# A graph attention layer on one core: four neighbouring rows to a partition, and outputs stored in place by SyncE

## The chip, the core and the metric

The kernel runs on one core of one Trainium2 chip. The metric is the time of one execution on the device in microseconds, the median of several runs. Lower is better.

## What is computed

One graph attention layer on 8,192 nodes with 256 features, four heads of 64. The adjacency matrix is 8,192 x 8,192 int32 with about four ones in a row (256 MB, almost all of what is read).

```python
h = jnp.maximum(_layernorm(x, axis=-1), 0.0)
support = (h @ weight).reshape(-1, H, D).transpose(1, 0, 2)
f1 = jnp.einsum('hnd,hd->hn', support, weight_u[..., 0])[:, None, :]
f2 = jnp.einsum('hnd,hd->hn', support, weight_v[..., 0])[:, :, None]
masked = jax.nn.leaky_relu(f1 + f2, 0.2) * adj
mask = masked != 0
e = jnp.where(mask, jnp.exp(masked - m), 0)          # m: maximum over the row's neighbours
attn = e / e.sum(axis=2, keepdims=True)              # 0 where a row has no neighbour
out = jnp.einsum('hnm,hmd->hnd', attn, support).transpose(1, 0, 2).reshape(-1, H * D)
return x + out + bias + h @ proj_w.T + proj_b
```

## The kernel before, in words

A tile is 128 rows of the matrix, one to a partition; there are 64. A tile of adjacency is loaded by SyncE (SP) in four units of 1 MB (128 rows of 8 KB) into a ring of six buffers, `adj_raw` (L306). SP waits, ahead of each load, until PE has used the unit that was six earlier.

PE packs a unit (`pack_unit`, L377): matmuls with powers of two as weights turn eight columns into the bits of one number, so that a tile becomes 1,024 words to a row in PSUM. DVE picks the 16 largest words of a row (`pick_words`, L721), and `split_words` makes column numbers of them.

**Dense stage**, loop over 16 groups of four tiles. SP loads x (L299), DVE normalises it, PE transposes and projects it (L348, L358), ACT copies the results to `stage` (L514) and stores one half to a table in HBM, `support_table` (L531). POOL adds up `base` = x + bias + projection (L646, L650; semaphore `s_based`). Between these PE packs tiles 1 to 16.

**Sparse stage**, loop over 34 groups of attention: 30 of two tiles and the last four of one tile. In a loop turn g, DVE, PE and ACT work through a fixed order on three groups. DVE lists the first five neighbours of group g + 1 (`list_own`, L776), and ACT computes distances for it (`distances`, L548). For group g, a one-hot matrix (L791) brings the remaining neighbours ("spill") into a further slot (PE `edge_records`, L415; DVE `list_spill`, L799). POOL gathers the neighbours' rows from the table, six indirect DMAs to a tile (L657), into one of three ring slots of `att`, which ACT has cleared before (L539). For group g - 1 come scores (L817), `row_scores` on PE (L422), shift and exponent (L572), and `weigh` (L865). For group g - 2 PE sums the weighted rows (`aggregate`, L438), and DVE writes `out_tile` = sum x 1/denominator + base (`output`, L877); ACT stores it, one tile at a time (`store_out`, L579, four buffers). In the same turns PE packs two tiles and one tile by turns, and DVE picks them, until all 64 are done.

At the hand-over between the two stages DVE waits for `s_based` (L881) before `list_own(0)`, and ACT waits for the landing of the table stores and for `s_based` (L582 to L586), clears the three ring slots and then computes `distances(0)`.

SP has one queue for x and adjacency loads in program order; at its end it waits for the stores (L326). A last branch, a dense computation for inputs with too many neighbours, is not taken with these data: `flag` stays 0.

Of the kernel before, what the change touches and what calls it, by code (L numbers as in the profile page):

```python
# [44 lines left out]
def gat_kernel(nc, x, adj, weight, weight_u, weight_v, bias, proj_wT, proj_b, out):  # L45
# [32 lines left out]
    with ExitStack() as ctx:  # L78
# [16 lines left out]
        spilled = sb("spilled", [P, TILES], BF16)  # L95
        out_tile = sb("out_tile", [P, 4, HF])

# [9 lines left out]
        assert 2 * XN + SN <= WIDE  # L107
        uv_tmp = out_tile[:].rearrange("p (q c) d -> p q c d", q=2)

# [79 lines left out]
        def buffer_of(t):  # L189
# [47 lines left out]
        s_out = sem("out_ready")  # L237
        s_stored = [sem(f"out_stored{b}") for b in range(4)]

# [16 lines left out]
        d_acc = sem("dense_accumulated")  # L256
        d_tail = sem("dense_tail_chain")
        d_out = sem("dense_out_ready")
        d_stored = sem("dense_out_stored")
# [5 lines left out]

        dn_adj = adj_raw[:, 0:UNITS].rearrange("p u s e -> p (u s e)")
        dn_adjf = att[:, 0:P]
        dn_diag, dn_s, dn_zero, dn_e, dn_eT = (
            att[:, P + q * H * P:P + (q + 1) * H * P].rearrange("p (h m) -> p h m", h=H) for q in range(5))
        dn_rest = att[:, P + 5 * H * P:]  # L270
        dn_acc = dn_rest[:, 0:HF]
# [12 lines left out]
        adj_rows = adj.rearrange("(t p) m -> t p m", p=P)  # L284
        table_rows = table[:, 0:HF].rearrange("(t p) d -> t p d", p=P)

# [6 lines left out]
        @block.sync  # L293
        def _(sp):
            def load_x(g):
                if g >= 2:
                    sp.wait_ge(s_xhat, LOAD * (g - 1))
                    sp.wait_ge(s_basev, LOAD * (g - 1))
                sp.dma_start(x_in[:, g % 2], x_v[g]).then_inc(s_x_in[g % 2], 16)  # L299

            def load_adj(t):
                for u in range(UNITS):
                    n = UNITS * t + u
                    if n >= HELD:
# [24 lines left out]
            with sp.If(sp.value_load(flag[0:1, 0:1], min_val=0, max_val=1) > 0):  # L329
                with sp.Fori(0, TILES) as i:  # L330
                    sp.wait_ge(d_init, i + 1)
                    sp.dma_start(dn_adj, adj_rows[i]).then_inc(d_adj_in, 16)
                    with sp.Fori(0, TILES) as c:
                        sp.wait_ge(d_acc, TILES * i + c + i + 1)
                        sp.dma_start(dn_sup, table_rows[c]).then_inc(d_sup_in, 16)
                    sp.wait_ge(d_out, i + 1)
                    sp.dma_start(out_v[i], out_tile[:, 0, :]).then_inc(d_stored, 16)
                sp.wait_ge(d_stored, 16 * TILES)
# [3 lines left out]
        def _(pe):  # L342
# [133 lines left out]
            with pe.If(pe.value_load(flag[0:1, 0:1], min_val=0, max_val=1) > 0):  # L476
# [3 lines left out]

                with pe.Fori(0, TILES) as i:
                    with pe.Fori(0, TILES) as c:
                        spread_f1(2 * TILES * i + c)
# [15 lines left out]
        def _(act):  # L499
# [19 lines left out]
            for g in range(LOADS):  # L519
# [66 lines left out]
            act.wait_ge(s_based, TILES)  # L586
            for g in range(RING):
                clear(g)
            distances(0)
            for g in range(G + 2):  # L590
                if g < G:
                    record_edges(g)
                if 0 < g <= G:
                    exponential(g - 1)
                if RING <= g + 1 < G:
                    clear(g + 1)
                if g >= 2:
                    store_out(g - 2)
                if g + 1 < G:
# [3 lines left out]
            with act.If(act.value_load(flag[0:1, 0:1], min_val=0, max_val=1) > 0):  # L603
                with act.Fori(0, TILES * TILES) as n:
                    act.wait_ge(d_shift, n + 1)
                    nc.scalar.activation(dn_e, dn_s, ACT.Exp).then_inc(d_exp, 1)
                    act.wait_ge(d_expT, n + 1)
                    nc.scalar.activation(dn_eT, ps_eT, ACT.Copy).then_inc(d_expT_sb, 1)

# [69 lines left out]
        def _(dve):  # L679
# [188 lines left out]
            def output(g, b):  # L868
# [56 lines left out]
            with dve.If(dve.value_load(flag[0:1, 0:1], min_val=0, max_val=1) > 0):  # L925
                LINKS = [8, 8]

                def dense_scores(i, c, second, link):
                    n = 2 * TILES * i + TILES * second + c
                    v.tensor_copy(dn_adjf, dn_adj[:, bass.ds(c * P, P)])  # L930
                    v.tensor_tensor(dn_diag, ident[:].unsqueeze(1).to_broadcast([P, H, P]),
# [19 lines left out]
                with dve.Fori(0, TILES) as i:  # L951
# [3 lines left out]
                    v.memset(dn_ones, 1.0).then_inc(d_tail, 1)  # L955
                    dve.wait_ge(d_tail, 7 * i + 4)
                    dve.sem_inc(d_init)
                    dve.sem_inc(d_acc)
                    dve.wait_ge(d_adj_in, 16 * (i + 1))
                    dve.sem_inc(s_gate_dve)  # L960
                    with dve.Fori(0, TILES) as c:
# [7 lines left out]
                    with dve.Fori(0, TILES) as c:  # L969
# [12 lines left out]
                    v.tensor_single_scalar(dn_den, dn_den, 0.5, ALU.max).then_inc(d_tail, 1)  # L982
                    dve.wait_ge(d_tail, 7 * i + 5)
                    v.reciprocal(dn_rden, dn_den).then_inc(d_tail, 1)
                    dve.wait_ge(d_tail, 7 * i + 6)
                    v.tensor_tensor(dn_acc.rearrange("p (h d) -> p h d", h=H), dn_acc.rearrange("p (h d) -> p h d", h=H),
                                    dn_rden.unsqueeze(2).to_broadcast([P, H, HD]), ALU.mult).then_inc(d_tail, 1)
                    dve.wait_ge(d_tail, 7 * i + 7)
                    v.tensor_tensor(out_tile[:, 0, :], dn_acc,
                                    base[:, bass.ds(i, 1), :].rearrange("p o d -> p (o d)"), ALU.add).then_inc(d_out, 1)  # L990
                    dve.wait_ge(d_stored, 16 * (i + 1))
# [22 lines left out]
```

## Time and profile before

| | us |
|---|---|
| median of 3 runs | 902.38 (900.77 to 904.18) |
| the profiled execution, its own time | 902.87 |
| its span in the profile | 901.2 |
| PE busy | 722.8 (80%), mean granted clock 0.872 |
| DVE busy | 647.9 (72%) |
| POOL busy | 531.0 (59%) |
| ACT busy | 128.5 (14%) |
| DMA: 329.83 MB in 82,624 packets | mean 366 GB/s |

Busy shares are means over both stages and the tail, which have different limits; the stretches have to be read one by one. DMA share is the mean busy share of the core's 16 DMA engines; packets that overlap let it come to a little over 1. PE's granted clock is given as a share of full speed. "Issue to landing" of a DMA is the time from its instruction until its semaphore has counted all of it.

### The profile page before, as it was taken

How to read it: one execution, taken by the hardware profiler on the slowest of the kernel's cores; microseconds unless marked ns; L12 is line 12 of the kernel's file. 1: busy time of each engine (PE TensorE's matmuls, PEld its weight loads, DVE VectorE, ACT ScalarE, POOL GpSimd, SP SyncE). 2: the span in 40 equal slices, each digit the busy share in tenths (PEclk: the TensorE clock that was granted, in tenths of full speed). 3: DMA queues.
4: the chain of work that ended last, by engine and by line, in shares of the span. 5: the costliest groups of instructions: out<-in, count | busy, mean ns of one | idle time of the engine just before them, and what ended most of it. 6: DMA issues, size and time to landing. Idle time of an engine off the chain costs nothing.

```text
span 901.2 us, 11337 instructions
## 1 busy us (share of the span) xinstructions
PE 722.8 (80%) x3015; PEld 441.2 (49%) x3015; DVE 647.9 (72%) x2781; ACT 128.5 (14%) x478; POOL 531.0 (59%) x598
## 2 busy tenths in 40 slices
PE   2989999999368868887887888888787888878855
PEld 1656666666224435454544545444453545445543
DVE  4556666565167977787879778796968779796864
ACT  0223333333110100000110000001000001100010
POOL 4444455545277766666667666666666666666350
PEclk9999999999768988788888879897887889888966
DMA  8999999999799999999999999999999999999220
GB/s 313 417 406 401 405 413 414 417 414 419 326 351 400 406 406 405 390 388 380 381 397 383 408 383 392 392 376 405 359 391 362 394 390 395 408 377 408 93 57 20
DMA packets 82624, 329.83 MB, mean 366 GB/s; under 512 B 13472, under 2 KB 40274, under 8 KB 49792
## 3 DMA queue, kind: packets, MB, share of 16 engines
q1 hardware_dynamic: 46464, 277.89, 77.1%
q0 software_dynamic: 18432, 34.30, 10.8%
q10 hardware_dynamic: 17664, 16.91, 5.4%
q8 instruction: 24, 0.39, 0.2%
q14 instruction: 40, 0.33, 0.1%
HBM read 328.99 MB, written 16.91 MB: 384 GB/s over the span
## 4 chain that ended last, share of the span: by engine, by line
PE 41%; DMA 26%; DVE 26%; issue 3%; ACT 1%; POOL 1%; SPq 1%; POOLq 0%; ACTq 0%
DMA adj_raw<-in_adj 22%; PE ps_words L377 10%; PE ps_agg L438 9%; PE ps_agg L358 6%; PE ps_two L358 6%; DVE att L865 6%; PE ps_two L377 5%; DVE out_tile L877 3%; DVE cand L721 3%; DMA att<-support_table,idx 2%; DMA support_table<-att 2%; PE ps_score L422 1%; DMA att<-in_x 1%; PE ps_words L369 1%; DVE onehotT L809 1%
## 5 line engine op out<-in xcount | busy, mean ns | idle before, releaser
L657 POOL DMA_INDIRECT att<-support_table,idx x384 | 418.0, 1088 | 229.8 <-issue 102.6
L377 PE MATMUL ps_words<-adj_raw,pack_w 128*128 128x512 fp8e4 x640 | 186.2, 428 | 25.9 <-DMA adj_raw<-in_adj 25.8
L438 PE MATMUL ps_agg<-att,ident 128*128 128x260 f32 x640 | 185.0, 445 | 14.6 <-DVE att L865 14.6
L438 PEld LDWEIGHTS ps_agg<-att,ident 128*128 128x128 f32 x640 | 140.4, 226 | 50.2 <-issue 25.4
L377 PE MATMUL ps_two<-adj_raw,pack_w 128*128 128x512 fp8e4 x384 | 119.3, 460 | 31.9 <-DMA adj_raw<-in_adj 31.9
L377 PEld LDWEIGHTS ps_words<-adj_raw,pack_w 128*128 128x128 bf16 x640 | 62.3, 106 | 125.0 <-DMA adj_raw<-in_adj 39.4
L865 DVE TENSOR_TENSOR att<-att 128x1536 f32<-128x1536 f32 x64 | 109.5, 1750 | 0.6 <-ACT att L572 0.6
L721 DVE MAX8 cand<-ps_words 128x8 f32<-128x128 f32 x320 | 67.1, 281 | 42.6 <-PE ps_words L377 42.6
L377 PEld LDWEIGHTS ps_two<-adj_raw,pack_w 128*128 128x128 bf16 x384 | 39.2, 113 | 98.4 <-DMA adj_raw<-in_adj 44.1
L648 POOL COPY record<-att 128x8 f32<-128x8 f32 x64 | 13.5, 211 | 116.5 <-ACT att L514 116.5
L358 PE MATMUL ps_agg<-w_all,hT 128*128 128x260 f32 x256 | 63.0, 389 | 4.1 <-ACT hT L510 4.1
L358 PE MATMUL ps_two<-w_all,hT 128*128 128x260 f32 x256 | 62.2, 386 | 4.0 <-ACT hT L510 4.0
L799 DVE TENSOR_SCALAR edge_slot<-edge_rec,edge_at 128x2 f32<-128x2 f32 (+1 forms) x34 | 8.2, 242 | 77.5 <-ACT edge_rec L566 77.5
L877 DVE SCALAR_TENSOR_TENSOR out_tile<-ps_agg,rdenom,base 128x64 f32<-128x64 f32 x256 | 55.1, 278 | 2.3
L358 PEld LDWEIGHTS ps_two<-w_all,hT 128*128 128x128 f32 x256 | 47.4, 191 | 13.0 <-ACT hT L510 5.0
L358 PEld LDWEIGHTS ps_agg<-w_all,hT 128*128 128x128 f32 x256 | 46.0, 190 | 13.5 <-ACT hT L510 7.9
L650 POOL TENSOR_TENSOR base<-base,att 128x256 f32<-128x256 f32 x64 | 47.9, 748 | 0.0
L415 PE MATMUL ps_list<-record,onehot 128*128 128x17 f32 x128 | 19.3, 263 | 35.6 <-DVE onehot L791 35.5
L646 POOL TENSOR_TENSOR base<-att,bias_row 128x256 f32<-128x256 f32 x64 | 47.1, 736 | 0.1
L721 DVE MAX8 cand<-ps_two 128x8 f32<-128x128 f32 x192 | 40.2, 280 | 6.9 <-PE ps_two L377 6.9
L566 ACT ACTIVATE edge_rec<-ps_list 128x34 f32<-128x34 f32 (+1 forms) x34 | 6.7, 198 | 252.4 <-PE ps_list L415 252.4
L755 DVE BATCH_NORM_STATS2 stats<-att 128x6 f32<-128x256 f32 x64 | 22.5, 413 | 26.2 <-DMA att<-in_x 26.1
(118 smaller groups left out, 827.2 us busy)
## 6 DMA issues: line engine op xcount, KB each, us to landing
adj_raw<-in_adj SPq DMA_DIRECT2D x256, 1024.0 KB, 14.2
support_table<-att ACTq DMA_DIRECT2D x16, 520.0 KB, 15.5
att<-in_x SPq DMA_DIRECT2D x16, 512.0 KB, 7.6
out<-out_tile ACTq DMA_DIRECT2D x64, 128.0 KB, 8.0
att<-support_table,idx POOLq DMA_INDIRECT x384, 6.3
w_all<-in_proj_wT SPq DMA_DIRECT2D x2, 128.0 KB, 5.6
w_all<-in_weight SPq DMA_DIRECT2D x2, 128.0 KB, 5.9
uv_row<-in_weight_u SPq DMA_DIRECT2D x1, 128.0 KB, 3.7
```

The lines of the kernel that those rows point to most:

```text
L358: mm = nc.tensor.matmul(ps_proj[t % 2][:, half, 0:ROW], hT[:, t % 2, c * P:(c + 1) * P], w_all[:, c, half, :], start=(c == 0), stop=(c == ...
L377: mm = nc.tensor.matmul(ps_words[buffer_of(t)][:, k * 512:(k + 1) * 512], pack_w[:, u * UT + s, :], adj_low[:, n % HELD, s, k * 512:(k + 1 ...
L415: mm = nc.tensor.matmul(ps_rec[:, b], onehot[:, g % 2, b], record[:, first + b, OWN:R_F1], start=True, stop=True)
L438: mm = nc.tensor.matmul(ps_agg[:, b, 0:ROW], ident[:] if k < OWN else onehotT[:, g % RING, b], gathered[:, g % RING, b, k], start=(k == 0) ...
L646: pool.tensor_tensor(base[:, t], x_in[:, g % 2, q, :], bias_row[:], ALU.add).then_inc(s_basev, 1)
L648: pool.tensor_copy(record[:, t, R_F2:].rearrange("p (a h) -> p a h", a=2), stage[:, g % 2, :, q, HF:])
L650: pool.tensor_tensor(base[:, t], base[:, t], stage[:, g % 2, 0, q, 0:HF], ALU.add).then_inc(s_based, 1)
L657: pool.indirect_dma_start(gathered[:, g % RING, b, k, :], None, table, bass.IndirectOffsetOnAxis(idx[:, g % RING, b, k:k + 1], 0), bounds_ ...
L721: last = v.max(cand[:, s * 8:(s + 1) * 8], ps[:, s * SEG:(s + 1) * SEG])
L755: last = v.bn_stats(stats[:, q, :], x_in[:, g % 2, q, :])
L865: v.tensor_tensor(r, r, rows[:, :, HF:].unsqueeze(3).to_broadcast([P, BLOCKS, H, HD]), ALU.mult).then_inc(s_weighted, 1)
L877: last = v.scalar_tensor_tensor(out_tile[:, t % 4, cols], ps_agg[:, b, cols], rdenom[:, b, h:h + 1], base[:, t, cols], ALU.mult, ALU.add)
```

## The change

It has three parts.

1. A load group of 512 rows is spread over partitions so that partition p holds rows 4p to 4p + 3; tile i of the group is row 4p + i. x, the table and the output of a group are then one run of 4 KB (table: 4,160 bytes) to a partition, instead of four runs of 1 KB. An adjacency unit has 128 runs of 8 KB as before, at a distance of four matrix rows (128 KB) instead of one (32 KB).
2. DVE's `output` writes over `base` instead of into `out_tile`; it has no store to wait for. `store_out` on ACT is gone. SP stores 15 groups of four tiles, 512 KB each, after its last load, and the last four tiles one by one. `out_tile` remains as `spare` for the unused branch and for weights at the start.
3. At the hand-over, ACT does `distances(0)` and `record_edges(0)` before it waits for the table stores and clears the ring, and DVE does `list_own(0)` and the first `pick_words` before it waits for `s_based`.

The dense branch at the end is rewritten to work with the new row order, and is left out here.

```diff
-        adj_v = adj.rearrange("(T p) (u e) -> T u p e", p=P, u=UNITS)
-        x_v = x.rearrange("(g i p) d -> g p i d", i=LOAD, p=P)
-        table_v = table.rearrange("(g i p) d -> g p i d", i=LOAD, p=P)
-        out_v = out.rearrange("(t p) d -> t p d", p=P)
+        adj_v = adj.rearrange("(g p i) (u e) -> g i u p e", i=LOAD, p=P, u=UNITS)
+        x_v = x.rearrange("(g p i) d -> g p (i d)", i=LOAD, p=P)
+        table_v = table.rearrange("(g p i) d -> g p (i d)", i=LOAD, p=P)
+        out_v = out.rearrange("(g p i) d -> g p (i d)", i=LOAD, p=P)
+        out_rows = out.rearrange("(g p i) d -> g i p d", i=LOAD, p=P)
...
-                sp.dma_start(x_in[:, g % 2], x_v[g]).then_inc(s_x_in[g % 2], 16)
+                sp.dma_start(x_in[:, g % 2].rearrange("p i d -> p (i d)"), x_v[g]).then_inc(s_x_in[g % 2], 16)
...
-                    sp.dma_start(adj_raw[:, n % HELD].rearrange("p s e -> p (s e)"), adj_v[t, u]).then_inc(s_adj_in[n % HELD], 16)
+                    sp.dma_start(adj_raw[:, n % HELD].rearrange("p s e -> p (s e)"),
+                                 adj_v[t // LOAD, t % LOAD, u]).then_inc(s_adj_in[n % HELD], 16)
...
             for t in range(LOADS, TILES):
                 load_adj(t)
-            for b in range(4):
-                sp.wait_ge(s_stored[b], 16 * (TILES // 4))
+            for g in range(LOADS - 1):
+                sp.wait_ge(s_out, LOAD * (g + 1))
+                sp.dma_start(out_v[g], base[:, LOAD * g:LOAD * (g + 1)].rearrange("p i d -> p (i d)")).then_inc(s_stored, 16)
+            for t in range(TILES - LOAD, TILES):
+                sp.wait_ge(s_out, t + 1)
+                sp.dma_start(out_rows[t // LOAD, t % LOAD], base[:, t]).then_inc(s_stored, 16)
+            sp.wait_ge(s_stored, 16 * (LOADS - 1 + LOAD))
...
-                act.dma_start(table_v[g], stage[:, g % 2, 1]).then_inc(s_rows_out[g % 2], 16)
+                act.dma_start(table_v[g], stage[:, g % 2, 1].rearrange("p i c -> p (i c)")).then_inc(s_rows_out[g % 2], 16)
...
-            def store_out(g):
-                first, size = groups[g]
-                for t in range(first, first + size):
-                    act.wait_ge(s_out, t + 1)
-                    act.dma_start(out_v[t], out_tile[:, t % 4, :]).then_inc(s_stored[t % 4], 16)
-            for b in range(2):
-                act.wait_ge(s_rows_out[b], 16 * (LOADS // 2))
-            act.wait_ge(s_xhat, TILES)
-            act.wait_ge(s_xT, TILES)
-            act.wait_ge(s_based, TILES)
-            for g in range(RING):
-                clear(g)
             distances(0)
             for g in range(G + 2):
                 if g < G:
                     record_edges(g)
+                if g == 0:
+                    for b in range(2):
+                        act.wait_ge(s_rows_out[b], 16 * (LOADS // 2))
+                    act.wait_ge(s_xhat, TILES)
+                    act.wait_ge(s_xT, TILES)
+                    act.wait_ge(s_based, TILES)
+                    for q in range(RING):
+                        clear(q)
                 if 0 < g <= G:
                     exponential(g - 1)
                 if RING <= g + 1 < G:
                     clear(g + 1)
-                if g >= 2:
-                    store_out(g - 2)
                 if g + 1 < G:
                     distances(g + 1)
...
-                if t >= 4:
-                    dve.wait_ge(s_stored[t % 4], 16 * (t // 4))
                 for h in range(H):
                     cols = slice(h * HD, (h + 1) * HD)
-                    last = v.scalar_tensor_tensor(out_tile[:, t % 4, cols], ps_agg[:, b, cols], rdenom[:, b, h:h + 1],
+                    last = v.scalar_tensor_tensor(base[:, t, cols], ps_agg[:, b, cols], rdenom[:, b, h:h + 1],
                                                   base[:, t, cols], ALU.mult, ALU.add)
                 last.then_inc(s_out, 1)
-            dve.wait_ge(s_based, TILES)
             list_own(0)
             for g in range(G + 2):
                 n = picked
                 for at, t in enumerate(picks[g][0:1]):
                     n = pick_words(t, at)
+                if g == 0:
+                    dve.wait_ge(s_based, TILES)
                 if g < G:
                     one_hot(g)
```

## Rows read from the trace of the kernel before

**Rows 1.** Windows: us, busy (instructions) by engine, clock, DMA share, GB/s

```profile
core 0: us, PE busy (x) PEld busy (x) DVE busy (x) ACT busy (x) POOL busy (x), PEclk, DMA share, GB/s
50.00:225.00 175.00, 171.43 (x794) 115.12 (x793) 109.85 (x464) 54.94 (x123) 88.00 (x164) 0.99 1.02 411
...
240.00:255.00 15.00, 8.01 (x28) 3.31 (x29) 5.46 (x25) 1.69 (x10) 6.94 (x7) 0.62 0.54 195
255.00:835.00 580.00, 465.14 (x1889) 271.28 (x1887) 460.99 (x1978) 56.50 (x296) 389.78 (x359) 0.84 1.00 391
835.00:855.00 20.00, 16.89 (x73) 10.91 (x70) 17.38 (x79) 1.89 (x11) 7.79 (x7) 0.91 0.22 69
```

**Rows 2.** Chain of waits in order of time: start us, us, what

```profile
104.70 2.02 PE ps_agg L358 x8
...
117.36 2.02 PE ps_agg L358 x8
...
812.18 1.89 PE ps_two L377 x4
```

**Rows 3.** DMA, 255 to 835: packets, MB, share; KB, us to landing

```profile
q1 hardware_dynamic: 25681, 187.07, 81.1%
...
q10 hardware_dynamic: 8060, 7.34, 3.7%
...
adj_raw<-in_adj SPq DMA_DIRECT2D x176, 1024.0 KB, 15.8
out<-out_tile ACTq DMA_DIRECT2D x56, 128.0 KB, 8.1
att<-support_table,idx POOLq DMA_INDIRECT x359, 6.3
```

**Rows 4.** Waits, 250 to 835 us: us in total, times, longest

```profile
ACT reach L548 <- DVE out_tile L877: 88.8, 28, 4.9
...
POOL att L657 <- issue: 98.6, 323, 0.4
...
PE ps_two L377 <- DMA adj_raw<-in_adj: 31.9, 19, 3.2
...
PE ps_words L377 <- DMA adj_raw<-in_adj: 25.5, 19, 2.2
```

**Rows 5.** Timeline of the hand-over: start us, us, what, [idle before <-releaser]

```profile
230.60 0.38 ACTq L531 DMA_DIRECT2D support_table<-att  x1
...
231.53 0.18 DVE L776 TENSOR_SCALAR held<-record 128x22 f32<-128x22 f32 x1 [8.61 <-POOL base L650]
...
244.93 0.51 ACT L539 ACTIVATE att<-row_no 128x48 f32<-128x48 f32 x3 [14.36 <-DMA support_table<-att]
...
246.23 1.21 POOL L657 DMA_INDIRECT att<-support_table,idx  x1 [14.73 <-ACT att L539]
...
246.99 1.03 PE L415 MATMUL ps_list<-record,onehot 128*128 128x17 f32 x4 [12.29 <-DVE onehot L791]
...
268.24 1.08 PE L422 MATMUL ps_score<-score_slot,onehotT 128*128 128x44 f32 x4 [4.78 <-DVE score_slot L831]
```

**Rows 6.** Timeline of the last groups

```profile
827.14 1.23 SPq L306 DMA_DIRECT2D adj_raw<-in_adj  x2
...
851.42 1.00 POOL L657 DMA_INDIRECT att<-support_table,idx  x1 [2.22 <-DVE idx L806]
...
860.65 0.17 DVE L817 TENSOR_TENSOR score<-att,record 128x20 f32<-128x20 f32 x1
```

**Rows 7.** Line L657 (gathers) after 835 us

```profile
DMA to landing us min/median/max: 2.5/2.7/5.9
```

**Rows 8.** DMA, 50 to 225 us

```profile
q10 hardware_dynamic: 7040, 7.11, 11.6%
...
support_table<-att ACTq DMA_DIRECT2D x14, 520.0 KB, 15.6
```

**Rows 9.** Page, part 2: the span in 40 equal slices

```profile
GB/s 313 417 406 401 405 413 414 417 414 419 326 351 400 406 406 405 390 388 380 381 397 383 408 383 392 392 376 405 359 391 362 394 390 395 408 377 408 93 57 20
```

More of the change, by code:

```diff
@@ L95, in gat_kernel @@
         spilled = sb("spilled", [P, TILES], BF16)
-        out_tile = sb("out_tile", [P, 4, HF])
+        spare = sb("spare", [P, 4, HF])
         WIDE = RING * GS * BLOCKS * ROW
@@ L107, in gat_kernel @@
         assert 2 * XN + SN <= WIDE
-        uv_tmp = out_tile[:].rearrange("p (q c) d -> p q c d", q=2)
+        uv_tmp = spare[:].rearrange("p (q c) d -> p q c d", q=2)
         ident = sb("ident", [P, P])
@@ L237, in gat_kernel @@
         s_out = sem("out_ready")
-        s_stored = [sem(f"out_stored{b}") for b in range(4)]
+        s_stored = sem("out_stored")
         s_check = sem("check_ready")
@@ L257, in gat_kernel @@
         d_tail = sem("dense_tail_chain")
+        d_x_in = sem("dense_x_in")
+        d_base = sem("dense_base_chain")
+        d_std = sem("dense_std_ready")
+        d_xT = sem("dense_xT_ready")
+        d_hT = sem("dense_hT_ready")
+        d_proj = sem("dense_projected")
         d_out = sem("dense_out_ready")
@@ L269, in gat_kernel @@
             att[:, P + q * H * P:P + (q + 1) * H * P].rearrange("p (h m) -> p h m", h=H) for q in range(5))
+        dn_out, dn_x, dn_xhat, dn_base = (spare[:, q, :] for q in range(4))
         dn_rest = att[:, P + 5 * H * P:]
@@ L277, in gat_kernel @@
         ps_eT = ps_words0[:, 512:512 + H * P].rearrange("p (h m) -> p h m", h=H)
-        adj_v = adj.rearrange("(T p) (u e) -> T u p e", p=P, u=UNITS)
-        x_v = x.rearrange("(g i p) d -> g p i d", i=LOAD, p=P)
-        table_v = table.rearrange("(g i p) d -> g p i d", i=LOAD, p=P)
-        out_v = out.rearrange("(t p) d -> t p d", p=P)
-        adj_rows = adj.rearrange("(t p) m -> t p m", p=P)
-        table_rows = table[:, 0:HF].rearrange("(t p) d -> t p d", p=P)
+        adj_v = adj.rearrange("(g p i) (u e) -> g i u p e", i=LOAD, p=P, u=UNITS)
[3 more added lines that the diff above has]
+        out_rows = out.rearrange("(g p i) d -> g i p d", i=LOAD, p=P)
+        x_rows = x.rearrange("(g p i) d -> g i p d", i=LOAD, p=P)
+        adj_rows = adj.rearrange("(g p i) m -> g i p m", i=LOAD, p=P)
+        table_rows = table[:, 0:HF].rearrange("(g p i) d -> g i p d", i=LOAD, p=P)
         POOL_CONSTS = 18
@@ L324, in _ @@
                 load_adj(t)
-            for b in range(4):
-                sp.wait_ge(s_stored[b], 16 * (TILES // 4))
+            for g in range(LOADS - 1):
[5 more added lines that the diff above has]
+            sp.wait_ge(s_stored, 16 * (LOADS - 1 + LOAD))
             sp.wait_ge(s_flag, 1)
             with sp.If(sp.value_load(flag[0:1, 0:1], min_val=0, max_val=1) > 0):
[L330 to L337, printed above, removed]
+                with sp.Fori(0, LOADS) as gi:
+                    for qi in range(LOAD):
+                        i = LOAD * gi + qi
+                        sp.wait_ge(d_init, i + 1)
+                        sp.dma_start(dn_x, x_rows[gi, qi]).then_inc(d_x_in, 16)
+                        sp.dma_start(dn_adj, adj_rows[gi, qi]).then_inc(d_adj_in, 16)
+                        with sp.Fori(0, LOADS) as gc:
+                            for qc in range(LOAD):
+                                c = LOAD * gc + qc
+                                sp.wait_ge(d_acc, TILES * i + c + i + 1)
+                                sp.dma_start(dn_sup, table_rows[gc, qc]).then_inc(d_sup_in, 16)
+                        sp.wait_ge(d_out, i + 1)
+                        sp.dma_start(out_rows[gi, qi], dn_out).then_inc(d_stored, 16)
                 sp.wait_ge(d_stored, 16 * TILES)
@@ L481, in _ @@
                 with pe.Fori(0, TILES) as i:
+                    pe.wait_ge(d_base, 6 * i + 4)
+                    for c in range(KC):
+                        mm = nc.tensor.transpose(ps_list[:, c * P:(c + 1) * P], dn_xhat[:, c * P:(c + 1) * P], ident[:])
+                    mm.then_inc(d_xT, 1)
+                    pe.wait_ge(d_hT, i + 1)
+                    for c in range(KC):
+                        mm = nc.tensor.matmul(ps_agg[:, 1, 0:HF], hT[:, 0, c * P:(c + 1) * P], w_all[:, c, 0, 0:HF],
+                                              start=(c == 0), stop=(c == KC - 1))
+                    mm.then_inc(d_proj, 1)
                     with pe.Fori(0, TILES) as c:
@@ L603, in _ @@
             with act.If(act.value_load(flag[0:1, 0:1], min_val=0, max_val=1) > 0):
[L604 to L608, printed above, removed]
+                with act.Fori(0, TILES) as i:
+                    act.wait_ge(d_base, 6 * i + 2)
+                    nc.scalar.activation(std[:, 0:1], mean_var[:, 0, 1:2], ACT.Sqrt,
+                                         bias=eps_col[:, 0:1]).then_inc(d_std, 1)
+                    act.wait_ge(d_xT, i + 1)
+                    nc.scalar.activation(hT[:, 0, :], ps_list[:, 0:KC * P], ACT.Relu).then_inc(d_hT, 1)
+                    with act.Fori(0, TILES) as c:
+                        n = TILES * i + c
+                        act.wait_ge(d_shift, n + 1)
+                        nc.scalar.activation(dn_e, dn_s, ACT.Exp).then_inc(d_exp, 1)
+                        act.wait_ge(d_expT, n + 1)
+                        nc.scalar.activation(dn_eT, ps_eT, ACT.Copy).then_inc(d_expT_sb, 1)
         @block.gpsimd
@@ L955, in _ @@
                     v.memset(dn_ones, 1.0).then_inc(d_tail, 1)
-                    dve.wait_ge(d_tail, 7 * i + 4)
+                    dve.wait_ge(d_tail, 8 * i + 4)
                     dve.sem_inc(d_init)
@@ L959, in _ @@
                     dve.wait_ge(d_adj_in, 16 * (i + 1))
+                    v.tensor_copy(dn_adjp.rearrange("p (g i m) -> p g i m", i=LOAD, m=P),
+                                  dn_adj.rearrange("p (g m i) -> p g i m", i=LOAD, m=P)).then_inc(d_tail, 1)
+                    dve.wait_ge(d_tail, 8 * i + 5)
+                    dve.sem_inc(s_gate_dve)
+                    dve.wait_ge(d_x_in, 16 * (i + 1))
+                    v.bn_stats(stats[:, 0, :], dn_x).then_inc(d_base, 1)
+                    dve.wait_ge(d_base, 6 * i + 1)
+                    dve.sem_inc(s_gate_dve)
+                    v.bn_aggr(mean_var[:, 0, :], stats[:, 0, :]).then_inc(d_base, 1)
+                    dve.wait_ge(d_std, i + 1)
+                    v.reciprocal(rstd[:, 0:1], std[:, 0:1]).then_inc(d_base, 1)
+                    dve.wait_ge(d_base, 6 * i + 3)
+                    v.tensor_scalar(dn_xhat, dn_x, mean_var[:, 0, 0:1], rstd[:, 0:1], ALU.subtract,
+                                    ALU.mult).then_inc(d_base, 1)
+                    v.tensor_tensor(dn_base, dn_x, bias_row[:], ALU.add).then_inc(d_base, 1)
+                    dve.wait_ge(d_base, 6 * i + 5)
+                    dve.wait_ge(d_proj, i + 1)
+                    v.tensor_tensor(dn_base, dn_base, ps_agg[:, 1, 0:HF], ALU.add).then_inc(d_base, 1)
+                    dve.wait_ge(d_base, 6 * i + 6)
                     dve.sem_inc(s_gate_dve)
@@ L982, in _ @@
                     v.tensor_single_scalar(dn_den, dn_den, 0.5, ALU.max).then_inc(d_tail, 1)
-                    dve.wait_ge(d_tail, 7 * i + 5)
+                    dve.wait_ge(d_tail, 8 * i + 6)
                     v.reciprocal(dn_rden, dn_den).then_inc(d_tail, 1)
-                    dve.wait_ge(d_tail, 7 * i + 6)
+                    dve.wait_ge(d_tail, 8 * i + 7)
                     v.tensor_tensor(dn_acc.rearrange("p (h d) -> p h d", h=H), dn_acc.rearrange("p (h d) -> p h d", h=H),
                                     dn_rden.unsqueeze(2).to_broadcast([P, H, HD]), ALU.mult).then_inc(d_tail, 1)
-                    dve.wait_ge(d_tail, 7 * i + 7)
-                    v.tensor_tensor(out_tile[:, 0, :], dn_acc,
-                                    base[:, bass.ds(i, 1), :].rearrange("p o d -> p (o d)"), ALU.add).then_inc(d_out, 1)
+                    dve.wait_ge(d_tail, 8 * i + 8)
+                    v.tensor_tensor(dn_out, dn_acc, dn_base, ALU.add).then_inc(d_out, 1)
                     dve.wait_ge(d_stored, 16 * (i + 1))
```

3 lines of the change are left out of this document (2 added, 1 removed).

## The prediction

> **What bounds the kernel now.** I read the table of windows first [rows 1]. In the dense stage (50 to 225 us) PE is busy 171.43 of 175 us and the DMA engines show a share of 1.02; in the sparse stage (255 to 835) the DMA share is 1.00 over 580 us while no engine passes 81%: PE 465.14, DVE 460.99, POOL 389.78. After 835 the DMA share falls to 0.22. So the first question is which of two full resources paces each stage.
>
> The dense stage belongs to PE. In the chain of waits the same piece of work of two neighbouring load groups starts at 104.70 and at 117.36, a period of 12.66 us [rows 2], and it repeats to the hundredth for a dozen groups; an arrival of data would not repeat so exactly. The sparse stage belongs to the DMA engines. An adjacency unit of 1 MB takes 15.8 us from issue to landing [rows 3]; 176 units in 580 us are one per 3.3 us, so about 4.8 of the six unit buffers are always under way, and PE waits for data 31.9 + 25.5 = 57.4 us in that stage [rows 4]. The last such arrival that the chain of waits follows ends at 812.18 [rows 2]. From there to the end, 89 us, the chain holds no adjacency load: it is the order of DVE, PE and POOL work of the last groups.
>
> One hole lies in the DMA stream between 10 and 835 us: in 240 to 255 us the share is 0.54 [rows 1], or (1.02 - 0.54) x 15 = 7.2 us lost. The timeline of the hand-over shows why [rows 5]. The last support_table store is issued at 230.60; ACT clears the ring only when it has landed, at 244.93, and queued behind that wait are ACT's distances(0); so PE's edge_records(0) comes at 246.99 after 12.29 us of idle time, adjacency units are not consumed, and all six buffers fill.
>
> **The change part by part.** The profiled execution took 902.87 us with a span of 901.2, the median of the runs is 902.38; I sum against 902.87 and carry the result to the median, 0.5 lower.
>
> (1) *Output stores leave the sparse stage.* 56 of 64 stores fall into it: queue q10 has 8,060 packets there, 56 x (128 + 16), and takes 3.7% of 16 engines over 580 us, 21.5 us [rows 3]. By bytes it is 7.34 MB at the 391 GB/s of the stage [rows 1], 18.8 us. As the engines are full, a packet that is not there is time for a load; I take 21, since the packets' own time is the nearer row, and keep 18.8 to 21.5. The engines can follow: POOL, the nearest, needs 389.78 us and 98.6 us between its issues [rows 1, 4], 488 of the 559 that remain.
>
> (2) *The same stores behind the last load.* SP issues its last load about 828 [rows 6]; 14 groups of four tiles are then finished, 7.34 MB. They stand in SP's queue behind the last loads, so nothing that is needed waits behind them, except SP's own later stores. At 391 GB/s they keep the engines busy for 18.8 us, from 835 to about 854 in the old time frame; 46 us follow for the other 1 MB. Cost nothing, if the gathers of the last groups have the cover. The gather of the spill slot issued at 851.42 is used at 860.65 [rows 6]; with the 6.3 us median of a loaded stage [rows 3] it lands at 857.7, against about 854 with the 2.7 us of the unloaded tail [rows 7]. Still 2.9 us of cover; without it each of the last groups could be late by the difference, 3.6 us. The last four stores stay single, and the last one is issued by SP instead of ACT: 0 within 0.1 us.
>
> (3) *ACT and DVE lose waits.* ACT's wait for out_tile ahead of distances, 88.8 us in total [rows 4], goes. But DVE does not wait for distances in the steady state; its one-hot comes after other DVE work. Taken as 0, bounds 0 to 3 us (if a thirtieth of it reached the path). DVE's wait for a stored out_tile never shows as idle time: 0. Writing base in place is the same instruction on the same sizes: 0.
>
> (4) *The hand-over.* list_own(0) and distances(0) no longer stand behind s_based and the table store. DVE's list_own(0), now at 231.53 after POOL's last base addition [rows 5], could run at 223; PE's offsets follow at once when it leaves the dense stage at 231, ACT's distances take 1 us, DVE first picks tile 16 (2.6 us, until 234), and edge_records(0) comes at about 234 instead of 246.99. So tiles 17 and 18 are packed 12 us earlier and units are consumed while DMA would have idled. Next in line is row_scores(0), which waits for the first gathers, at 268.24 now [rows 5]. These start at 246.23 behind the clear, that is behind the table store. A store of 8 packets per engine lands in 8.1 us under load and one of 32 in 15.6 [rows 3, 8]: 0.31 us per packet. The table store is cut from 32 to 8 larger packets per engine, so by this row it lands in about 8.1 + 8 x 0.14 = 9.2 us (3 KB more at 47 ns per KB, q10's packet time), instead of 14.3. row_scores(0) then comes at about 263. By then PE has consumed units up to tile 19's second, so loads for 83 units have been let go; from 231 on some 13 units, the table store and the gathers make 35 us of transfers, more than the 32 us until 263. DMA therefore should not idle. Bounds 0 (the gathers hold PE so long that the hole only moves) to 7.2; I take 6.
>
> (5) *Larger packets for x and support_table in the dense stage.* These carry 512 packets of 1 KB per group each, now 128 of 4 KB. DMA time saved is below 1 us per group, but the stage is PE's: 0 (0 to 0.5 for the third x load, for which PE once waits).
>
> (6) *Adjacency rows four apart.* A unit still is 128 runs of 8 KB, now 128 KB apart instead of 32. No row shows another distance. The nearest rows are the slices of the dense stage, 401 to 419 GB/s [rows 9], a spread of 2.2% about the middle; on the loads' 81.1% of 580 us, 470 us, it is 10 us to either side. In the dense stage a gain is worth nothing. I take 0. The Trainium skill, DMA: Bandwidth & Descriptors, in Latency and other measured facts, speaks against the change: row pitches at large powers of two lower the rate of a copy, 207 GB/s at 512 KiB against 214 unhurt, and half at 4 MiB; the pitch here is a quarter of its smallest. As an estimate from that page, 3.3% on 470 us would be 15.5 us and the time 891. No run so far shows it.
>
> Sum: -21 - 6 = -27, so 902.87 - 27 = 875.9, and 875.4 beside the median.
>
> **Rivals.** *A, the stage is not really DMA's:* PE, DVE and POOL wait for each other in a fixed order, and freed transfers only turn into other waits. For it: PE idles on DMA only 57.4 of 580 us [rows 4], a loop of 80% busy engines has little air. Against: 57.4 is well over the 21 asked for, and the loads are always queued. If half of (1) is lost: 902.4 - 10.5 - 6 = 886; if all, 896. Chance 0.15.
>
> *B, the stores collide in the tail.* If the 4 KB writes need twice their time (38 us, until 873 in the old frame), gathers of three of the last groups land 3.6 us later each: +11, so 886. Chance 0.07.
>
> *C, adjacency reads at the wider distance are slower; this is the one that ends slower.* Each 1% more per packet costs 4.7 us in the sparse stage, and 1.75 in the dense one, where the share of 1.02 leaves no slack: 6.5 together. From 27 / 6.5 = 4.2% on it eats all; at 8% the time is 902.4 - 27 + 52 = 927. Against: every packet remains 8 KB of one run. For: the distance is four times the only one that the rows show. Chance 0.08 for slower, 0.06 for a smaller loss that leaves within 0.5% of now.
>
> *D, the hand-over gains nothing* (table store no faster): 881. This lies in the main range.
>
> **How the numbers follow.** Forecast as summed, D included: 0.64; A 0.15, B 0.07, C 0.14. Range of the forecast itself: 902.4 - 21.5 - 7.2 - half of (6)'s 10 = 868 to 902.4 - 18.8 + 5 = 889. For 8 in 10 I take 866 to 892, which adds B and most of A. A difference of under 0.5% (4.5 us) can't be told from none: faster 0.86, same 0.06, slower 0.08.
>
> **What would show it.** (1) right: the load stream ends (share falls from 1.0) near 808 instead of 835, and q10 carries the table stores alone; an adjacency unit lands faster per unit of time at the same 16-engine share. If the end of loads moves but PE waits for DMA vanish and others rise, A. (2) right: a full DMA share for about 19 us after the last load and the same 89 us from PE's last data wait to the end; longer means B. (4) right: edge_records(0) near 234, no slice with a share under 0.9 between 230 and 270, the table store landing in about 9 us. (6): packet time of q1 for a unit, and the period of 12.66 in the dense stage; longer means C. The forecast is wrong most likely if (6) is not zero.

## The result and the profile after

The changed kernel takes 873.36 us (median of 8 runs, 871.80 to 876.16); the kernel before took 902.84 us in the same runs. The ratio is 0.9676, with a 95% interval of 0.9657 to 0.9695: 3.2% faster. The forecast was 875.4 (866 to 892). Ratios, here and below, compare the executions that lie within 1.5% of a kernel's fastest; only e10_small_table has others, seven of its twelve, the profiled one among them. The profiled execution took 872.69 us with a span of 870.9.

The windows of the changed kernel, for the stretches that answer to [rows 1], shifted where its load stream ends earlier:

```profile
core 0: us, PE busy (x) PEld busy (x) DVE busy (x) ACT busy (x) POOL busy (x), PEclk, DMA share, GB/s
50.00:225.00 175.00, 171.43 (x795) 115.30 (x794) 111.11 (x466) 55.53 (x123) 86.12 (x163) 0.99 1.01 411
240.00:255.00 15.00, 9.62 (x26) 3.20 (x24) 5.49 (x27) 2.69 (x8) 11.65 (x12) 0.54 1.01 407
255.00:806.00 551.00, 446.19 (x1870) 264.23 (x1871) 457.30 (x1954) 55.45 (x288) 385.52 (x355) 0.87 1.00 392
806.00:826.00 20.00, 16.24 (x74) 10.27 (x71) 17.43 (x80) 2.63 (x16) 7.45 (x8) 0.95 1.02 411
826.00:870.00 44.00, 22.66 (x69) 17.53 (x69) 25.31 (x112) 2.14 (x12) 13.48 (x12) 0.68 0.18 56
```

The dense stage is as it was: PE busy 171.43 of 175 us. The hole at 240 to 255 us is gone (DMA share 1.01 instead of 0.54). The full share now goes on to 826 us, and its last 20 us are the output stores, as forecast (19). SP's queue q1 has in 806 to 826 us

```profile
q1 hardware_dynamic: 2010, 7.60, 93.6%
```

and 14 groups of four tiles come to 14 x (128 + 16) = 2,016 packets and 7.34 MB.

Its DMA view for the sparse stage, against [rows 3], with queue shares, issues, KB each and us to landing:

```profile
q1 hardware_dynamic: 25228, 183.72, 84.1%
q0 software_dynamic: 17058, 31.78, 15.9%
...
adj_raw<-in_adj SPq DMA_DIRECT2D x172, 1024.0 KB, 15.4
...
out<-base SPq DMA_DIRECT2D x8, 512.0 KB, 14.1
```

ACT's queue, q10, has no row any more. Of its 3.7%, the loads on q1 have 3.0 (84.1% against 81.1%) and the gathers on q0 0.6 (15.9% against 15.3%). The eight stores of the last row have been issued before 806 us and stand behind the loads.

The timeline of the hand-over, against [rows 5]:

```profile
230.59 0.34 ACTq L564 DMA_DIRECT2D support_table<-att  x1
...
233.90 0.62 PE L438 MATMUL ps_list<-record,onehot 128*128 128x17 f32 x4 [0.61 <-DVE onehot L824]
...
238.50 0.51 ACT L572 ACTIVATE att<-row_no 128x48 f32<-128x48 f32 x3 [3.74 <-DMA support_table<-att]
...
239.79 1.28 POOL L690 DMA_INDIRECT att<-support_table,idx  x1 [8.30 <-ACT att L572]
...
262.56 1.08 PE L445 MATMUL ps_score<-score_slot,onehotT 128*128 128x44 f32 x4 [9.41 <-DVE score_slot L864]
```

edge_records(0) comes at 233.90 (forecast 234, before 246.99). The last table store lands 7.9 us after its issue, where 9.2 was forecast and 14.3 was before. row_scores(0) comes at 262.56 (forecast 263, before 268.24).

The last data wait in the chain, against the last line of [rows 2]:

```profile
770.87 12.42 DMA adj_raw<-in_adj
783.34 1.39 PE ps_two L400 x4
```

It ends at 783.3 instead of 812.18, 28.9 us earlier; from there to the end of the span it is 870.9 - 783.3 = 87.6 us, where it was 89.0. So the tail has not paid for the stores that now lie beside it. PE still waits 24.4 + 18.7 = 43.1 us for data between 250 and 806 us, where it was 57.4 [rows 4]; by the prediction's sign of rival A these waits would have vanished.

### The profile page after: what moved, and what is told of

The parts are those of the page before. It is cut to its first block, busy times and chain, and to the rows that moved or that the text cites. A ratio compares the mean times of both kernels' runs of the same rounds, so it can differ in the third digit from the quotient of the medians.

```text
span 870.9 us, 11231 instructions
## 1 busy us (share of the span) xinstructions
PE 709.6 (81%) x3015; PEld 435.6 (50%) x3015; DVE 650.1 (75%) x2781; ACT 130.8 (15%) x478; POOL 530.3 (61%) x598
## 4 chain that ended last, share of the span: by engine, by line
PE 42%; DVE 27%; DMA 24%; issue 3%; ACT 1%; POOL 1%; SPq 1%; POOLq 0%; ACTq 0%
DMA adj_raw<-in_adj 19%; PE ps_words L400 11%; PE ps_agg L461 9%; DVE att L898 7%; PE ps_agg L381 7%; PE ps_two L381 6%; PE ps_two L400 4%; DVE cand L754 3%; DVE base L908 3%; DMA att<-support_table,idx 3%; PE ps_score L445 2%; DMA att<-in_x 1%; PE ps_words L392 1%; DMA support_table<-att 1%; DVE onehotT L842 1%
## 5 line engine op out<-in xcount | busy, mean ns | idle before, releaser
L461 PE MATMUL ps_agg<-att,ident 128*128 128x260 f32 x640 | 179.3, 434 | 14.4 <-DVE att L898 14.4
L461 PEld LDWEIGHTS ps_agg<-att,ident 128*128 128x128 f32 x640 | 136.4, 220 | 47.8 <-issue 24.1
L400 PE MATMUL ps_two<-adj_raw,pack_w 128*128 128x512 fp8e4 x384 | 113.2, 441 | 24.8 <-DMA adj_raw<-in_adj 24.8
L908 DVE SCALAR_TENSOR_TENSOR base<-ps_agg,rdenom,base 128x64 f32<-128x64 f32 x256 | 55.0, 277 | 2.3
L445 PE MATMUL ps_score<-score_slot,onehotT 128*128 128x44 f32 x128 | 23.9, 321 | 25.9 <-DVE score_slot L864 25.9
L438 PE MATMUL ps_list<-record,onehot 128*128 128x17 f32 x128 | 18.9, 259 | 26.4 <-DVE onehot L824 26.3
```

Of the source, the lines that this page charges most:

```text
L400: mm = nc.tensor.matmul(ps_words[buffer_of(t)][:, k * 512:(k + 1) * 512], pack_w[:, u * UT + s, :], adj_low[:, n % HELD, s, k * 512:(k + 1 ...
L438: mm = nc.tensor.matmul(ps_rec[:, b], onehot[:, g % 2, b], record[:, first + b, OWN:R_F1], start=True, stop=True)
L445: mm = nc.tensor.matmul(ps_row[:, b].rearrange("p k h -> p (k h)"), onehotT[:, g % RING, b], score_slot[:, b].rearrange("p k h -> p (k h)" ...
L461: mm = nc.tensor.matmul(ps_agg[:, b, 0:ROW], ident[:] if k < OWN else onehotT[:, g % RING, b], gathered[:, g % RING, b, k], start=(k == 0) ...
L908: last = v.scalar_tensor_tensor(base[:, t, cols], ps_agg[:, b, cols], rdenom[:, b, h:h + 1], base[:, t, cols], ALU.mult, ALU.add)
```

## The experiments

Two theories had to be told apart for each term of the sum. Were the stores worth their DMA time, or the waits that ACT and DVE lost with them? Does the gain at the hand-over come from the new order of work or from something else? And is a distance of 128 KB between the 8 KB runs of a load free?

### Each part alone

**e1_handover**, part 3 alone: the `distances(0)` and `list_own(0)` hunks of the diff above, applied to the kernel before.

> The kernel before with part 3 alone: ACT does distances(0) and record_edges(0) ahead of its waits for the table stores, DVE lists and picks ahead of s_based. Theory: edge_records(0) comes at about 234 us instead of 246.99, adjacency units are consumed, and the hole of 7.2 us in the DMA stream closes though the table store still takes 14 us to land: 5 to 7 us faster, 896 to 898. Rival: the first row_scores, at 268 as before because the gathers still wait for the table store, holds PE so long that the hole only moves: 0 to 1 us.

Measured: 898.28 us against 902.04, ratio 0.9963 (0.9950 to 0.9976). It is 3.8 us faster, less than the theory wanted and more than the rival allowed. Its windows show why; the columns are those of [rows 1]:

```profile
240.00:255.00 15.00, 8.64 (x26) 3.07 (x24) 5.59 (x27) 3.09 (x11) 7.00 (x7) 0.61 1.02 419
255.00:270.00 15.00, 1.83 (x7) 1.27 (x8) 2.91 (x16) 0.00 (x0) 11.34 (x13) 0.50 0.84 321
270.00:300.00 30.00, 26.17 (x109) 14.52 (x107) 25.42 (x101) 3.27 (x18) 23.60 (x22) 0.82 0.93 343
```

and its timeline names the new wait:

```profile
233.87 0.62 PE L415 MATMUL ps_list<-record,onehot 128*128 128x17 f32 x4 [0.62 <-DVE onehot L792]
...
268.17 1.08 PE L422 MATMUL ps_score<-score_slot,onehotT 128*128 128x44 f32 x4 [15.79 <-DVE score_slot L832]
```

edge_records(0) is at 233.87 as forecast, but PE then stands 15.79 us in front of row_scores(0), whose gathers still wait for a table store that takes 14 us. The hole is (1.02 - 0.84) x 15 + (1.02 - 0.93) x 30 = 5.4 us, where it was 7.2. It has moved by 15 to 30 us: the rival, for the most part. The smaller hole accounts for 1.8 of the 3.8 us; the other 2 are not located. In slices of 2 us the hole begins at 265 or so:

```profile
264.00:266.00 2.00, 0.00 (x0) 0.00 (x0) 0.00 (x0) 0.00 (x0) 1.39 (x3) 0.50 0.95 366
266.00:268.00 2.00, 0.00 (x0) 0.00 (x0) 1.08 (x7) 0.00 (x0) 1.70 (x2) 0.50 0.59 197
268.00:270.00 2.00, 1.83 (x7) 1.27 (x8) 1.83 (x10) 0.00 (x0) 1.39 (x3) 0.50 0.16 41
270.00:272.00 2.00, 2.00 (x6) 0.63 (x5) 0.54 (x3) 0.00 (x0) 1.70 (x2) 0.50 0.53 135
```

**e2_stores**, part 2 alone; `output` and ACT are changed as in the diff above, and SP's stores keep the old row order:

```diff
+            out_four = out.rearrange("(g i p) d -> g p i d", i=LOAD, p=P)
+            for g in range(LOADS - 1):
+                sp.wait_ge(s_out, LOAD * (g + 1))
+                sp.dma_start(out_four[g], base[:, LOAD * g:LOAD * (g + 1)]).then_inc(s_stored, 16)
```

> The kernel before with part 2 alone: output written over base, stored by SP behind the last load, four tiles at once, in the old row order, so in runs of 1 KB. The branch that these data do not take is left as it was. Theory: 56 stores of 0.37 us of all engines leave the sparse stage: 19 to 22 us faster, 881 to 884, and the stores fill the DMA engines for about 20 us after the last load without making the tail longer. Rival A (the sparse stage is a loop of engines): 10 us or less. Rival B (1 KB stores in the tail delay the last gathers): the tail from PE's last data wait to the end grows from 89 to 95 us or more.

Measured: 885.30 us, ratio 0.9822 (0.9807 to 0.9837), 16.7 us faster. The last data wait ends at 793.9 (782.36 + 11.52 in its chain of waits) and the span at 882.9: a tail of 89.0 us, exactly that of before. Rival B is out even with stores in runs of 1 KB. Rival A (10 us or less) is out too. But the theory's 19 to 22 was not reached either.

**e4_left_out**, the stores of 56 tiles not made at all, and with them SP's and DVE's waits for these stores:

```diff
-                sp.wait_ge(s_stored[b], 16 * (TILES // 4))
+                sp.wait_ge(s_stored[b], 16 * 2)
...
                     act.wait_ge(s_out, t + 1)
-                    act.dma_start(out_v[t], out_tile[:, t % 4, :]).then_inc(s_stored[t % 4], 16)
+                    if t >= 56:
+                        act.dma_start(out_v[t], out_tile[:, t % 4, :]).then_inc(s_stored[t % 4], 16)
...
-                if t >= 4:
-                    dve.wait_ge(s_stored[t % 4], 16 * (t // 4))
+                if t >= 60:
+                    dve.wait_ge(s_stored[t % 4], 16)
```

> The kernel before with the stores of tiles 0 to 55 left out altogether (their rows of the output are not written); ACT still waits for each out_tile as before. Theory: what the stores cost is DMA time, so this is as fast as moving them: 19 to 22 us faster. Rival: the gain comes from the waits that ACT and DVE lose, 88.8 us in total on ACT; then this kernel, which keeps ACT's, is hardly faster than before, 0 to 3 us.

Measured: 884.91 us, ratio 0.9817 (0.9801 to 0.9833), 17.1 us faster: the same as moving them, though ACT still waits 73.2 us for out_tile in this kernel. So ACT's wait was worth nothing and the DMA time was worth 17. DVE's wait for a store went in both kernels, so the pair does not test it; in the kernel before no idle time of DVE is put down to a store. Why not 21? The DMA view of both kernels from 255 us to each one's last data wait (557 and 538 us) shows it. Before:

```profile
q1 hardware_dynamic: 24620, 179.31, 81.0%
q0 software_dynamic: 16571, 30.80, 15.3%
q10 hardware_dynamic: 7732, 7.05, 3.7%
```

With the stores left out:

```profile
q1 hardware_dynamic: 24547, 178.77, 83.8%
q0 software_dynamic: 16521, 30.69, 15.9%
```

The same loads and gathers (0.3% less) took 19 us less, or 17.4 if the 0.3% is put back. In the first stretch stand 54 stores, worth 3.7% of 557 = 20.6 us. The shares add up to 100.0% there and to 99.7% here: 1.6 us of the freed time is idle. The rest of the difference, some 1.6 us, is not located.

**e3_rows**, part 1 alone: the rearranged views of the diff above, with the output still stored by ACT, `act.dma_start(out_rows[t // LOAD, t % LOAD], out_tile[:, t % 4, :])`.

> The kernel before with part 1 alone: four neighbouring rows to a partition for x, table, adjacency and output; the outputs are still stored one tile at a time by ACT, in runs of 1 KB. The branch that these data do not take is left as it was. Theory: adjacency units move at the same rate, the dense stage keeps its period of 12.66 us, and the last table store lands in 8 to 9 us instead of 14.3, so that the hole at the hand-over shrinks by about as much: 4 to 6 us faster, 897 to 899. Rival C: 128 KB between runs costs rate, each 1% is 6.5 us: slower than before from 1% on.

Measured: 889.44 us, ratio 0.9873 (0.9853 to 0.9894), 12.6 us faster, twice what was expected. Its windows and its DMA view:

```profile
225.00:240.00 15.00, 8.09 (x35) 4.24 (x33) 4.18 (x22) 2.53 (x12) 4.89 (x8) 0.91 0.99 415
240.00:255.00 15.00, 12.06 (x40) 3.95 (x37) 9.75 (x47) 2.64 (x8) 11.65 (x12) 0.73 0.96 364
255.00:270.00 15.00, 8.10 (x25) 3.96 (x26) 8.81 (x32) 1.50 (x8) 11.64 (x12) 0.50 1.02 400
270.00:300.00 30.00, 27.43 (x123) 17.10 (x120) 27.08 (x125) 2.30 (x13) 23.10 (x22) 0.92 1.02 401
```

```profile
support_table<-att ACTq DMA_DIRECT2D x16, 520.0 KB, 8.3
```

With the old order of work edge_records(0) comes at 237.69 and row_scores(0) at 259.15, and the hole shrinks to (1.02 - 0.99) x 15 + (1.02 - 0.96) x 15 = 1.4 us, because the table stores land in 8.3 us instead of 15.5. That is 5.8 us of the 12.6. Another 2.7 us stand in front of it: the last table store is issued at 227.92 instead of 230.60. At 48 us, after the same pause for the third x load, PE's granted clock stayed at its higher level, 1.00, in this execution; before, and in the changed kernel's profile, it fell to 0.50 for some microseconds. e11 tries what a head start of that kind is worth. The remaining 4 us or so are not located by these rows.

### Pairs

**e8_no_rows**, parts 2 and 3 without 1.

> Parts 2 and 3 without part 1: the old row order, tiles of 128 neighbouring rows, stores of four tiles in runs of 1 KB. The branch that these data do not take is left as it was. Theory: the new hand-over closes the hole even with a table store that lands in 14 us, so the row order adds nothing on top: 873 to 876. Rival: the row order is worth what it was alone, 4 to 6 us, also on top: 877 to 880.

Measured: 881.58 us, ratio 0.9779 (0.9760 to 0.9799). The changed kernel has 0.9676: part 1 is worth 8 us on top of the other two, and the theory, by which it was worth nothing there, falls; the rival (877 to 880) still had it too low. The hole stands at 255 to 300 us again, with shares of 0.90 and 0.88, (1.02 - 0.90) x 15 + (1.02 - 0.88) x 30 = 6.0 us:

```profile
255.00:270.00 15.00, 0.89 (x5) 0.89 (x6) 2.00 (x12) 0.00 (x0) 11.36 (x12) 0.52 0.90 345
270.00:300.00 30.00, 25.69 (x104) 13.88 (x105) 24.52 (x97) 3.34 (x18) 23.55 (x22) 0.84 0.88 324
```

This is the condition of the prediction's rival D, a table store that is no faster, and close to its 881. The price agrees by luck: D has 21 for the stores and nothing for the order, the runs have 16.7 and 3.7 (885.30 to 881.58).

**e9_no_handover**, parts 1 and 2 without 3.

> The changed kernel with part 3 undone: parts 1 and 2 with the old order at the hand-over. Theory after the first runs: what closes the hole in the DMA stream is the early landing of the table store (part 1), through the first gathers; the new order on ACT and DVE adds only the 3.5 us between edge_records(0) at about 237 and 234, and not all of it: 1 to 3 us slower than the changed kernel, 874 to 877. Rival: the order is worth as much as it was alone, 3.8 us, or more: 877 to 880.

Measured: 874.26 us, ratio 0.9702 (0.9686 to 0.9717); the interval overlaps that of the changed kernel. The hole is as in e3, (1.02 - 1.01) x 15 + (1.02 - 0.94) x 15 = 1.4 us:

```profile
225.00:240.00 15.00, 8.15 (x36) 4.34 (x35) 3.57 (x19) 2.90 (x12) 4.48 (x7) 0.93 1.01 423
240.00:255.00 15.00, 12.77 (x41) 4.24 (x39) 10.35 (x50) 2.64 (x8) 11.34 (x13) 0.73 0.94 352
```

The new order of work adds 1 us or nothing once the table store lands early.

**e10_small_table**, the changed kernel with each table store in four DMAs:

```diff
-                act.dma_start(table_v[g], stage[:, g % 2, 1].rearrange("p i c -> p (i c)")).then_inc(s_rows_out[g % 2], 16)
+                for i in range(LOAD):
+                    act.dma_start(table_one[g, i], stage[:, g % 2, 1, i, :]).then_inc(s_rows_out[g % 2], 16)
...
```

> The changed kernel with each table store cut into four DMAs of 128 runs of 1,040 bytes, as many packets as before the change. Theory: the last table store again takes 14 us to land, the first row_scores comes at 268 instead of 262, and the hole in the DMA stream is back at 255 to 300 us, 6 us: 878 to 882. Rival: what part 1 adds beside the other two comes from elsewhere in the sparse stage: 872 to 875.

Measured: 917.48 us, 898.63 to 925.16, with a ratio of 1.0057 (1.0020 to 1.0093) to before. Neither theory expected that, and the total tells nothing about the hand-over, because the edit hurts the dense stage: in its profile the last table store is issued at 271.53 us instead of 230.59. From its timeline, and from its waits in 40 to 260 us:

```profile
158.42 2.31 ACTq L566 DMA_DIRECT2D support_table<-att  x4
160.83 0.38 ACT L544 ACTIVATE hT<-ps_list 128x256 f32<-128x256 f32 x1 [2.44 <-issue]
```

```profile
PE ps_agg L382 <- ACT hT L544: 26.3, 14, 2.2
```

Issuing four stores in a row holds ACT for 1.8 to 2.3 us, so the next hT comes late and PE loses 26.3 us; what else delays that stage is not located. At the hand-over itself the profile agrees with the theory: row_scores(0) comes 36.9 us after the table store's issue (308.42 against 271.53), as before the change (37.6) and not as after it (32.0), and behind it a hole of 5.4 us is back:

```profile
300.00:315.00 15.00, 4.52 (x16) 2.50 (x16) 5.19 (x27) 0.34 (x2) 11.64 (x12) 0.60 0.75 272
315.00:330.00 15.00, 14.04 (x56) 8.78 (x56) 12.84 (x54) 1.37 (x7) 11.64 (x12) 0.77 0.93 336
```

### The tail, the distance, and a try at more

**e5_tail**, the changed kernel without its first 14 group stores (`for g in range(LOADS - 2, LOADS - 1)`).

> The changed kernel with its first 14 group stores left out (tiles 0 to 55 of the output are not written). Theory: these stores lie beside the tail and cost nothing: within 1 us of the changed kernel, 872 to 874. Rival B: they delay the last gathers: 3 to 11 us faster than the changed kernel.

Measured: 873.50 us, ratio 0.9687 (0.9670 to 0.9704): the 14 stores cost nothing in the tail.

**e7_pitch512k, e12_pitch1m, e6_pitch2m**: 16, 32 and 64 rows to a partition. The last one's views:

```diff
-        adj_v = adj.rearrange("(g p i) (u e) -> g i u p e", i=LOAD, p=P, u=UNITS)
+        adj_v = adj.rearrange("(p g i) (u e) -> g i u p e", i=LOAD, p=P, u=UNITS)
...
```

> The changed kernel with 16 neighbouring rows to a partition: the runs of a unit lie 512 KB apart. The branch that these data do not take is left as it was. Theory: within 3 us of 873. Rival C: between the changed kernel and the one with 2 MB. By the Trainium skill, DMA: Bandwidth & Descriptors, Latency and other measured facts (207 GB/s at 512 KiB against 214), the estimate would be a loss of 3.3%, some 20 us.

> The changed kernel with 32 neighbouring rows to a partition: runs 1 MB apart. The branch that these data do not take is left as it was. At 512 KB the time was that of the changed kernel, at 2 MB 186 us more. Theory: there is a distance up to which the loads lose nothing; if 1 MB lies below it, 872 to 876, and if the loss sets in gradually, between 890 and 970.

> The changed kernel with 64 neighbouring rows to a partition instead of four: partition p holds rows 64p to 64p + 63, so the 128 runs of 8 KB of an adjacency unit lie 2 MB apart instead of 128 KB; x, table and output keep runs of 4 KB, 64 KB apart. The branch that these data do not take is left as it was. Theory: only the length of a run counts, the time stays within 3 us of 873. Rival C: the distance counts; each 1% of rate lost costs 6 us, and a loss of 5% is 30 us. By the Trainium skill, DMA: Bandwidth & Descriptors, Latency and other measured facts (164 GB/s at 2 MiB against 214), the estimate would be a loss of 23%, over 150 us.

Measured: 873.96 us at 512 KB (0.9697, 0.9678 to 0.9715), 872.77 at 1 MB (0.9665, 0.9650 to 0.9680), 1058.91 at 2 MB (1.1748, 1.1699 to 1.1797). Up to 1 MB the distance costs nothing that these runs can measure. Windows of the kernel with 2 MB:

```profile
60.00:225.00 165.00, 139.97 (x580) 90.61 (x580) 80.57 (x337) 39.16 (x90) 65.98 (x120) 0.90 1.00 319
300.00:780.00 480.00, 344.71 (x1298) 188.43 (x1298) 321.74 (x1373) 40.13 (x205) 274.38 (x255) 0.77 0.99 324
```

The engines are as full, but move 319 GB/s where the changed kernel moves 412 in the same first stretch, 23% less; PE has to wait in the dense stage too. The Trainium skill, DMA: Bandwidth & Descriptors, in Latency and other measured facts, has 164 against 214 GB/s for copies between HBM tensors with a pitch of 2 MiB, also 23% less. For 512 KiB it has 207, a loss of 3%, which the loads here do not show: 873.96 us against 873.36.

**e11_x_early**: SP loads x of a group ahead of its adjacency, POOL adds x and bias for four tiles in a row.

```diff
-                load_adj(g)
-                load_x(g)
+                load_x(g)
+                load_adj(g)
...
```

> The changed kernel, with SP loading x of a group ahead of the group's adjacency instead of after it, and POOL adding x and bias for the four tiles of a group in a row, so that x buffers come free a group's time earlier. PE then does not idle for 3.7 us at 44 to 48 us and does not fall to half its clock after it. Theory: the dense stage ends up to 6 us earlier, and the DMA stream, which PE paces there, gets part of it: 2 to 5 us faster than the changed kernel, 868 to 871. Rival: the DMA engines are full from 10 us on whatever PE does, so their end stays where it is: 872 to 874.

Measured: 874.64 us, ratio 0.9697 (0.9679 to 0.9714). The pause at 44 to 50 us is gone: PE is busy for all 6.00 us there, 2.34 in the changed kernel, and the last table store is issued at 226.98 instead of 230.59. Yet the total is no better: the DMA engines show a share of 1.02 or so in either case, and 3.6 us of PE time in front of them buy nothing that can be measured. So it is doubtful that e3's 2.7 us explain a part of its gain.

## Why the prediction was right, and which terms were not

**What bounds the stages** held. The sparse stage is DMA time: moving the stores and leaving them out gave the same (0.9822 and 0.9817). Rival A, by which half or all of it would be lost, did not come.

**Term (1)**, 21 us for the stores, was mis-sized: alone they are worth 16.7 (e2), 17.1 when left out (e4). I took the packets' own share as the nearer row and kept 18.8, the bytes at the rate of the stage, as the lower end; the lower end was nearer, and still too high. Two of the 56 stores came after the last data wait and could shift nothing, and part of the freed time turned into idle engine time.

**Term (2)**, nothing for the tail, held: 87.6 us after, 89.0 before, and e5 is as fast. The gathers after 806 us landed in 2.8 to 4.4 us, under the 6.3 that the cover was worked out for.

**Term (3)**, nothing for the lost waits, held for ACT (e4).

**Term (4)**, 6 us for the hand-over, had all its times within 1.5 us: edge_records(0), the landing of the table store, row_scores(0). Its count of transfers held as well: 35 us from 231 on is until 266, and in e1, where row_scores(0) comes only at 268, the engines run dry from about 265. What it had wrong is what the 6 us hang on. It put them to the new order of work, with the earlier landing as a further condition. The order alone leaves 5.4 of the hole's 7.2 us and gains 3.8 (e1); the larger packets alone leave 1.4 (e3); with them the order adds 1 us or nothing (e9).

**Term (5)**, nothing for larger packets in the dense stage, held for the stage: its PE time is unchanged, and a head start there bought nothing that could be measured (e11). But the packets of the last table store, which I had priced under (4), were the largest part of what part 1 brings.

**Term (6)**, nothing for the distance, held at 128 KB and up to 1 MB; rival C needed 2 MB.

As the parts stack, by medians: 16.7 for the stores, 11.0 for part 1 on top (885.30 to 874.26), 0.9 for the order: 28.6 of the 29.5 us measured. Of part 1's 11.0 the hole explains 5.8. The DMA views of e2 and e9 from 225 to 300 us, in this order, place some more:

```profile
q1 hardware_dynamic: 3144, 22.91, 75.5%
...
q10 hardware_dynamic: 842, 0.84, 3.2%
```

```profile
q1 hardware_dynamic: 3473, 25.31, 83.9%
...
q10 hardware_dynamic: 144, 0.53, 1.7%
```

SP's loads get 2.40 MB further in e9's profiled execution. From 300 to 780 us both move 159 MB on that queue, 0.332 MB per us, so 2.40 MB are an estimated 7.2 us: the hole, and about 1 us that the table store's fewer packets leave free, (3.2% - 1.7%) x 75. At 225 us e9 is 0.49 MB ahead (83.15 against 82.66), 1.5 us. Some 2.3 of the 11.0 stay open.

So the forecast's 27 for a gain of 29.5 is in part luck: term (1) was 4 us too large, and what part 1 and the order bring beside the stores is 11.9 (885.30 to 873.36) instead of 6. The two errors offset each other.

## What to carry to other kernels

When the DMA engines are full all the way, a store is worth about its bytes at the stage's rate (here 16.7 us of 18.8), and it is free wherever the engines are idle anyway: behind the last load, if the tail is bound by something else. A store that someone waits for should be cut into few large packets when another queue is full: here 520 KB landed in 15.5 us as 32 packets per engine and in 8.4 as 8. After an edit that removes a wait, look at what the engine meets next: here PE met the gathers of the same store 15 us later, and the hole only moved.

## What the runs showed of the hardware

- The same 520 KB took 15.2 to 15.6 us to land under load as 512 packets of 1,040 bytes, and 7.8 to 8.5 us as 128 of 4,160; 128 KB as 128 packets of 1,024 bytes took 8.1 [rows 3].
- With adjacency runs of 8 KB at distances of 32 KB, 128 KB, 512 KB and 1 MB the DMA engines moved 411 to 413 GB/s between 60 and 225 us, and 319 at 2 MB, 23% less than at 128 KB.
- Four DMA instructions issued in a row by ACT took 1.8 to 2.3 us in the busy dense stage, against 0.34 for one of the same bytes. Why the DMA share fell there as well (0.92 in 50 to 225 us) stays open.
